# Attention on one Trainium2 core: value products issued two units at a time, row-maximum chunks placed around them

## The chip, the cores and the metric

The kernel runs on one NeuronCore of one Trainium2 chip. The metric is the device time of an execution in microseconds. Engines are named as the profile names them: PE is TensorE (its matrix multiplies; PEld are its weight loads), DVE is VectorE, ACT is ScalarE, POOL is GpSimd, and SP is SyncE, which here issues DMAs.

## What is computed

The reference is a transformer block on `x` of shape (4, 1024, 128), float32. Six modulation rows per batch come from `silu(c) @ wmod`. Then, per batch:

```
h = layernorm(x) * (1 + ca) + sa
Q, K, V = heads(h)                       # 16 heads of 8
scores = Q K^T / sqrt(8) + lam * (tanh(Q) J) tanh(K)^T
probs = softmax(where(causal, -inf, scores))
x = x + ga * ((probs V) Wo^T + bo)
h = layernorm(x) * (1 + cb) + sb
x = x + gb * ffn(h)                      # 8 experts, one per token by argmax(h @ centroids^T)
```

The softmax needs the maximum of each row of scores before the exponentials are taken; the kernel computes those maxima exactly, in a pass of its own.

## The kernel before

**Stages.** After setup and the projections of the first batch comes attention, in 16 groups: 4 batches of 4 groups of 4 heads. Then the tokens, sorted by expert, go through the experts in 46 tiles. The projections of the next batch, and what follows attention for the batch before (output projection, routing, scattering), are steps that are fitted into the groups.

**A group.** Its scores are made transposed, in 12 units: unit u holds 128 keys against one half (512) of the queries, for 4 heads. The causal mask leaves units 0 to 3 with 512, 384, 256 and 128 queries, units 4 to 8 with 512, and units 9 to 11 with 384, 256 and 128. `attention(b, body)` in `pe` (line 1268) goes through units and heads. For each head it issues one bf16 score matmul (line 1285) of 99 rows, in which the row maxima, split into bf16 terms, are subtracted too; units on the diagonal get a second matmul that adds the mask (line 1289). A score lies in one of three PSUM banks (`SB_ = 3`, banks 4 to 6), so `pe.wait_ge(exp_ok, ...)` lets score n + 3 start only after the exp of score n. ScalarE takes the exp into one of four buffers `PT` (`EB = 4`, line 1041).

**Products.** `products(b, g, u)` (line 1246) multiplies the exps of a unit with the values: four float32 matmuls, one for each head, side by side in column strips of 32 (line 1259; a trace has eight instructions for them), into bank 7, which collects half a group: units 0 to 3, then 4 to 11. Before, a list `trail` holds units whose scores are issued; once it is longer than `LAG = 2`, the oldest unit's products are issued. So the products of unit u stand behind the scores of unit u + 2. The list is local to a batch, and at a batch's end the products of the last three units are issued in a row. `evacuate(b, g, half)` (line 1017) on ScalarE copies bank 7 to `OT`, from which SP stores it; it stood behind the exps of unit 5 (first half), of unit 1 of the next group (second half), or behind the batch's last exp.

**Maxima.** The row maxima of later groups are made meanwhile: 22 chunks for each group (`CHUNKS`, line 205), each with a bf16 matmul of plain scores (line 1219, and a mask at line 1224 for narrow ones) into four PSUM banks (0 to 3), a wide chunk taking two of them, and a reduction on VectorE (line 1704 for 640 to 1024 columns of one head, line 1711 for several heads together). "T" turns a group's maxima into a row (line 1207 on PE; four instructions on VectorE), and SP sends that row into the score matmuls' operands. `maximum(...)` in `pe` waits until the bank's last user has been read (`max_used`, `act_used`). In the same sequence, and in the same banks, stand projection steps ("P") and steps on the finished batch ("R", "D").

**What sets the order.** `schedule(prep, post, last)` (line 263) is a planner that runs when the kernel is built. It goes through the 48 slots (a slot is one head's scores) with a clock that grows by `SLOT_COST[i]` and by TensorE's cost of every step placed; a step is placed behind slot i once the sum of VectorE's costs, scaled by `pace`, falls behind the clock less 1400:

```
clock += SLOT_COST[i]
while m < len(seq) and (sum(c[0] for c in cost[:m]) * pace <= clock + LEAD or i == NU * HG - 1):
    clock += cost[m][1]
    slots.append(i)
```

Before, `SLOT_COST` spread the cost of the products evenly: 0.87 ns per column and 70 for the diagonal, for each head's slot.

Of the kernel before, what the change touches and what calls it, by code (L numbers as in the profile page):

```python
# [15 lines left out]
P = 128  # L16
TB = S // P
NT = B * TB
HG = 4
NG = H // HG  # L20
GROUPS = B * NG
HALF = 512
# [24 lines left out]
def build(nc, x, Wq, bq, Wk, bk, Wv, bv, Wo, bo, J, lam, cent, gamma, beta, W1, b1, W2, b2, c, wmod, out):  # L47
    ctx = ExitStack()
    with ctx:
# [149 lines left out]
        UNITS = [(qc, kb) for qc in range(2) for kb in range(4 * qc + 4)]  # L199
        NU = len(UNITS)  # L200
        DIAG = [u for u, (qc, kb) in enumerate(UNITS) if kb >= 4 * qc]
        HALF_END = {max(u for u, (qc, _) in enumerate(UNITS) if qc == q): q for q in range(2)}
        LAG = 2
# [21 lines left out]
                [("m", 1, 0), ("m", 1, 1), ("T", 0, 0)] + [("m", 1, k) for k in range(2, EARLY)]  # L225


        SLOT_COST = [70 * (kb >= 4 * qc) + (HALF - max(0, kb - 4 * qc) * P) * 0.87 for qc, kb in UNITS for h in range(HG)]

# [30 lines left out]
        def schedule(prep, post, last):  # L262
# [3 lines left out]
            for g in range(NG):  # L266
# [11 lines left out]
                for i in range(NU * HG):  # L278
                    clock += SLOT_COST[i]
                    while m < len(seq) and (sum(c[0] for c in cost[:m]) * pace <= clock + LEAD or i == NU * HG - 1):  # L280
# [584 lines left out]
        def _(act):  # L865
# [152 lines left out]
            def evacuate(b, g, half):  # L1018
                act.wait_ge(pv_ok, (b * NG + g) * NU + max(u for u in HALF_END if HALF_END[u] == half) + 1 + EB)

                act.wait_ge(ot_out[half], (b * NG + g + 1) * 16)
                a.activation(OT[:, half, :], PS[:, 7, :], ACT.Copy).then_inc(ot_ok, 1)

            def attention(b, body):
                steps = act_steps(body)
                for g in range(NG):
# [6 lines left out]
                    for u, (qc, kb) in enumerate(UNITS):  # L1033
                        off = max(0, kb - 4 * qc) * P
                        for h in range(HG):
# [9 lines left out]
                            for at, step, ahead in steps.get((g, u), ()):  # L1045
                                if at == h:
                                    step(b + ahead)
                        if u == LAG + 3:
                            evacuate(b, g, 0)
                        if u == LAG - 1 and g:  # L1050
                            evacuate(b, g - 1, 1)
                if body == "last":
                    begin_tiles()
                evacuate(b, NG - 1, 1)

            def begin_tiles():
                act.wait_ge(tiles_ok, 1)
# [49 lines left out]
        def _(pe):  # L1107
# [157 lines left out]
            pe.wait_ge(w_ev, 16)  # L1265
            pe.wait_ge(mod_ok, 1)

            def attention(b, body):
                trail = []
                for g in range(NG):  # L1270
                    gi = b * NG + g
                    todo = BODIES[body][0][g]
                    for u, (qc, kb) in enumerate(UNITS):
# [6 lines left out]
                        for h in range(HG):  # L1280
# [11 lines left out]
                            for i, _, kind, place, ahead, k in [it for it in todo if it[1] == n and it[2] != "D"]:  # L1292
                                maximum(kind, place, k, freed(body, b, i), BANKS[body][i][0],
                                        b + {"P": 1, "R": -1}.get(kind, (g + ahead) // NG), gi + ahead)
                        trail.append((g, u))
                        if len(trail) > LAG:
                            products(b, *trail.pop(0))
                for g, u in trail:
                    products(b, g, u)
            attention(0, "first")  # L1300
            for b in range(1, B - 1):
                attention(b, "middle")
            attention(B - 1, "last")

            def tail(k):
                bank, before = TAIL_BANKS[k]
# [564 lines left out]
```

## Time and profile before

| | |
|---|---|
| time, median of three runs | 765.92 us (765.19 to 767.51) |
| profiled execution, first to last instruction | 763.0 us |
| PE busy, of that span | 676.8 us (89%) |
| PEld | 341.9 us (45%) |
| DVE | 542.5 us (71%) |
| ACT | 500.7 us (66%) |
| POOL | 257.0 us (34%) |
| chain that ended last | PE 53%, DVE 17%, ACT 11%, DMA 6%, issue 6% |

The profile is of one execution; its own time is the span of 763.0 us and what lies before the first and behind the last instruction, so the span stands 2.9 us under the median of the three timed runs. Busy times overlap between engines and don't add up to the span. Matmuls are pipelined: PE's busy time contains the time in which a matmul's results still come out, so a PE busy for 95% of a stretch isn't a PE at its peak, and how long a matmul holds the engine is read from the start of the next one. Where a timeline row says x8 or x24, so many instructions were merged.

### The profile page before, as it was taken

The numbers are of one execution on the slowest core, as the hardware profiler recorded it, in microseconds if no ns is written. First come the engines' busy times: TensorE is split into PE (matmuls) and PEld (weight loads), VectorE is DVE, ScalarE is ACT, GpSimd is POOL, SyncE is SP. The second block draws the span as 40 slices with busy tenths as digits, with TensorE's granted clock in tenths as the row PEclk, the third lists the DMA queues.
The fourth block names the chain that finished last, engine by engine and source line by source line (L and its number), as shares of the span: only waits on it lengthen the run. The fifth ranks groups of instructions, "written<-read, shape, count | busy, mean of one in ns | idle before, by whom it ended". The sixth has DMA issues, their size and how long they took to land.

```text
span 763.0 us, 15337 instructions
## 1 busy us (share of the span) xinstructions
PE 676.8 (89%) x5199; PEld 341.9 (45%) x5199; DVE 542.5 (71%) x1248; ACT 500.7 (66%) x1182; POOL 257.0 (34%) x340
## 2 busy tenths in 40 slices
PE   3668899999999998999999989999998989898793
PEld 2244334333333433444334434343443325888793
DVE  6969766887866787777667878778877802797553
ACT  1422577766768876667877676867576788666572
POOL 2006609200201843513129334120261300456643
PEclk9956899999999999999999999999999999999997
DMA  8377542333321250614304324326131463532510
GB/s 223 138 241 258 201 138 70 127 108 105 119 64 64 71 180 10 202 34 162 119 18 132 120 86 128 115 102 168 38 103 44 169 206 107 164 100 77 157 35 11
DMA packets 56213, 89.88 MB, mean 118 GB/s; under 512 B 11025, under 2 KB 26925, under 8 KB 55880
## 3 DMA queue, kind: packets, MB, share of 16 engines
q1 hardware_dynamic: 50484, 79.01, 33.2%
q0 software_dynamic: 3392, 7.90, 2.9%
q10 hardware_dynamic: 2260, 2.00, 0.9%
q8 instruction: 42, 0.69, 0.4%
q14 instruction: 35, 0.29, 0.1%
HBM read 50.07 MB, written 36.86 MB: 114 GB/s over the span
## 4 chain that ended last, share of the span: by engine, by line
PE 53%; DVE 17%; ACT 11%; DMA 6%; issue 6%; SPq 3%; ACTq 1%; POOL 1%; DVEq 0%; POOLq 0%
PE PS L1259 15%; PE PS L1219 12%; PE PS L1285 11%; ACT arenaA L1041 7%; DVE PS L1704 5%; PE PS L1347 3%; DVE block_max L1711 3%; PE PS L1336 3%; ACT arenaB L958 2%; PE PS L1289 2%; SPq L395 2%; DVE arenaB L1382 2%; PE PS L1224 1%; DMA arenaB<-r_den 1%; DVE arenaA L1382 1%
## 5 line engine op out<-in xcount | busy, mean ns | idle before, releaser
L1041 ACT ACTIVATE arenaA<-PS 128x512 f32<-128x512 f32 (+3 forms) x768 | 332.3, 497 | 142.8 <-PE PS L1289 97.1
L1704 DVE CUSTOM_DVE_ANT_0 PS<-PS,mask 128x1024 f32<-128x1024 f32 (+3 forms) x256 | 261.4, 1035 | 87.9 <-PE PS L1219 84.8
L1285 PE MATMUL PS<-arenaA 99*128 99x512 bf16 (+3 forms) x768 | 221.3, 332 | 14.6 <-ACT arenaA L1041 11.6
L1219 PE MATMUL PS<-arenaA 96*128 96x512 bf16 (+3 forms) x768 | 200.1, 337 | 19.8 <-DVE block_max L1711 7.9
L1285 PEld LDWEIGHTS PS<-arenaA 99*128 99x128 bf16 x768 | 71.5, 97 | 202.1 <-ACT arenaA L1041 143.1
L1259 PE MATMUL PS<-arenaA,Vs 128*9 128x512 f32 (+3 forms) x1536 | 158.3, 488 | 0.0
L1711 DVE TENSOR_REDUCE block_max<-PS 128x8 f32<-128x1024 f32 (+1 forms) x96 | 100.3, 1045 | 29.6 <-PE PS L1224 27.8
L1219 PEld LDWEIGHTS PS<-arenaA 96*128 96x128 bf16 x768 | 66.9, 100 | 84.8 <-DVE maxima L1704 28.2
L1289 PE MATMUL PS<-after,identb 128*128 128x128 bf16 x512 | 104.3, 221 | 0.0
L857 POOL DMA_INDIRECT out_dram<-arenaA x46 | 46.8, 1018 | 79.6 <-DVE arenaA L1382 76.7
L1090 ACT ACTIVATE arenaA<-PS,b1p 128x128 f32<-128x128 f32 x184 | 53.0, 375 | 26.1 <-PE PS L1336 26.0
L1336 PE MATMUL PS<-arenaA 128*128 128x128 f32 x368 | 51.4, 284 | 6.5 <-DVE arenaA L1827 6.4
L1347 PE MATMUL PS<-arenaA 128*128 x368 | 50.1, 281 | 1.8 <-issue 1.8
L1289 PEld LDWEIGHTS PS<-after,identb 128*128 128x128 bf16 x512 | 50.5, 99 | 2.3
L1224 PE MATMUL PS<-identb,after 128*128 128x128 bf16 x256 | 50.9, 227 | 0.0
L1336 PEld LDWEIGHTS PS<-arenaA 128*128 128x128 f32 x368 | 46.1, 197 | 9.8 <-DVE arenaA L1827 9.7
L800 POOL DMA_INDIRECT by_expert<-arenaB,slot x24 | 23.6, 982 | 72.1 <-PE PS L1259 72.1
L1259 PEld LDWEIGHTS PS<-arenaA,Vs 128*9 128x9 f32 x1536 | 24.6, 88 | 51.0 <-ACT arenaA L1041 27.0
L1347 PEld LDWEIGHTS PS<-arenaA 128*128 128x128 f32 x368 | 45.9, 196 | 2.3 <-issue 2.3
L669 POOL TENSOR_TENSOR arenaB<-arenaB 128x1024 f32<-128x1024 f32 x12 | 25.6, 2136 | 55.6 <-ACT arenaB L899 55.6
L1704 DVE DVE_READ_ACCUMULATOR2_ANT maxima<- 128x1 f32 x256 | 35.5, 138 | 0.2
L1827 DVE COPY arenaA<-PS 128x128 f32<-128x128 f32 x46 | 12.9, 282 | 29.4 <-PE PS L1327 29.3
(220 smaller groups left out, 686.9 us busy)
## 6 DMA issues: line engine op xcount, KB each, us to landing
arenaA<-k_parts SPq DMA_DIRECT2D x96, 128.0 KB, 2.7
arenaA<-q_parts SPq DMA_DIRECT2D x93, 128.0 KB, 2.6
o_raw<-OT SPq DMA_DIRECT2D x32, 256.0 KB, 2.0
arenaA<-by_expert SPq DMA_DIRECT2D x31, 192.5 KB, 3.1
q_parts<-arenaB SPq DMA_DIRECT2D x18, 256.0 KB, 3.4
k_parts<-arenaB SPq DMA_DIRECT2D x18, 256.0 KB, 4.3
arenaA<-in_L_ffn_W_dram SPq DMA_DIRECT2D x2, 2048.0 KB, 10.7
w_turned<-arenaA SPq DMA_DIRECT2D x2, 2048.0 KB, 6.9
```

What stands on the lines that cost most here:

```text
L857: g.indirect_dma_start(out_rows, bass.IndirectOffsetOnAxis(ap=XSI[n % NX][:, TOKEN:GATE], axis=0), YS[:, n % U, :], None, bounds_check=B * ...
L1041: a.activation(PT[:, u % EB, h, off:HALF], PS[:, 4 + n % SB_, off:HALF], ACT.Exp).then_inc(exp_ok, 1)
L1090: last = a.activation(HR[:, n % 3, k * P:(k + 1) * P], PS[:, 3 + n % 2, k * P:(k + 1) * P], ACT.Relu, bias=b1p[:, bass.ds(expert[n] * FC + ...
L1219: last = mm(PS[:, place + c0 // HALF, at:at + c1 - c0], SQ(g, h)[0:KROWS, t * P:(t + 1) * P], SK(g, h)[0:KROWS, c0:c1], start=(at == 0), s ...
L1224: last = mm(diag, after[:, :], identb[:, :], start=False, stop=True, skip_group_check=True)
L1259: last = mm(PS[32 * h:32 * h + VW, 7, off:HALF], Vs[:, g, (kb * HG + h) * VW:(kb * HG + h + 1) * VW], PT[:, u % EB, h, off:HALF], start=(k ...
L1285: last = mm(bank[:, off:HALF], SK(g, h)[0:MROWS, kb * P:(kb + 1) * P], SQ(g, h)[0:MROWS, qc * HALF + off:(qc + 1) * HALF], start=True, sto ...
L1289: last = mm(bank[:, off:off + P], identb[:, :], after[:, :], start=False, stop=True, skip_group_check=True)
L1336: last = mm(PS[:, 3 + n % 2, k * P:(k + 1) * P], W1C[n % 3][:, k * P:(k + 1) * P], XT[:, n % 3, :], start=(k == 0), stop=True, skip_group_ ...
L1347: last = mm(PS[:, 6 + n % 2, 0:D], HR[:, n % 3, k * P:(k + 1) * P], W2T[:, bass.ds(expert[n] * FF + k * P, P)], start=(k == 0), stop=(k == ...
L1704: v.tensor_tensor_reduce(out=src, in0=src, in1=mask[:, S - n:S], scale=1.0, scalar=-3e38, op0=ALU.add, op1=ALU.max, accum_out=maxima[:, pl ...
L1711: v.tensor_reduce(block_max[:, place % 2, heads[0]:heads[-1] + 1, t, 0:t + 1], src.rearrange("p h (c q) -> p h c q", q=P), AX.X, ALU.max). ...
```

## The change

Four things change; no instruction is added or removed.

1. `trail` lives through all batches, and its length decides in another way: once it holds four units (`LAG + 2`), which is behind every second unit, the products of the two oldest are issued one after the other. The products of units u - 3 and u - 2 stand behind the scores of unit u, for odd u. Behind the last batch the two units that are left follow at once.
2. `evacuate` moves: first half behind head 1 of unit 6, second half behind head 1 of unit 2 of the next group, across batches too; only the last group's stands at the end.
3. `SLOT_COST` holds the scores alone (0.42 ns per column, 58 for the diagonal), and the first slot of every even unit but unit 0 holds the pair in front of it as one lump: 200 ns and 1.67 ns per column of both units.
4. So `schedule` puts the steps of the maxima elsewhere, with the same costs, `pace` rule and `LEAD` as before.

```diff
@@ -225,7 +225,10 @@
                 [("m", 1, 0), ("m", 1, 1), ("T", 0, 0)] + [("m", 1, k) for k in range(2, EARLY)]
 
 
-        SLOT_COST = [70 * (kb >= 4 * qc) + (HALF - max(0, kb - 4 * qc) * P) * 0.87 for qc, kb in UNITS for h in range(HG)]
+        WIDTH = [HALF - max(0, kb - 4 * qc) * P for qc, kb in UNITS]
+        PAIR_COST = lambda u: 200 + 1.67 * (WIDTH[u - LAG - 2] + WIDTH[u - LAG - 1])
+        SLOT_COST = [58 * (u in DIAG) + WIDTH[u] * 0.42 + (PAIR_COST(u) if h == 0 and u % 2 == 0 and u else 0)
+                     for u in range(NU) for h in range(HG)]
 
 
 
@@ -1045,13 +1048,14 @@
                             for at, step, ahead in steps.get((g, u), ()):
                                 if at == h:
                                     step(b + ahead)
-                        if u == LAG + 3:
-                            evacuate(b, g, 0)
-                        if u == LAG - 1 and g:
-                            evacuate(b, g - 1, 1)
+                            if u == LAG + 4 and h == 1:
+                                evacuate(b, g, 0)
+                            if u == LAG and h == 1 and b * NG + g:
+                                before = b * NG + g - 1
+                                evacuate(before // NG, before % NG, 1)
                 if body == "last":
                     begin_tiles()
-                evacuate(b, NG - 1, 1)
+                    evacuate(b, NG - 1, 1)
 
             def begin_tiles():
                 act.wait_ge(tiles_ok, 1)
@@ -1265,8 +1269,9 @@
             pe.wait_ge(w_ev, 16)
             pe.wait_ge(mod_ok, 1)
 
+            trail = []
+
             def attention(b, body):
-                trail = []
                 for g in range(NG):
                     gi = b * NG + g
                     todo = BODIES[body][0][g]
@@ -1292,15 +1297,16 @@
                             for i, _, kind, place, ahead, k in [it for it in todo if it[1] == n and it[2] != "D"]:
                                 maximum(kind, place, k, freed(body, b, i), BANKS[body][i][0],
                                         b + {"P": 1, "R": -1}.get(kind, (g + ahead) // NG), gi + ahead)
-                        trail.append((g, u))
-                        if len(trail) > LAG:
-                            products(b, *trail.pop(0))
-                for g, u in trail:
-                    products(b, g, u)
+                        trail.append((b, g, u))
+                        if len(trail) == LAG + 2:
+                            products(*trail.pop(0))
+                            products(*trail.pop(0))
             attention(0, "first")
             for b in range(1, B - 1):
                 attention(b, "middle")
             attention(B - 1, "last")
+            for unit in trail:
+                products(*unit)
 
             def tail(k):
                 bank, before = TAIL_BANKS[k]
```

How the instructions stand, from the built programs (lines 1219, 1285 and 1289 of before are 1223, 1290 and 1294 of the change, 1259 is 1263, 1207 is 1211, 1022 and 1041 are 1025 and 1044).

PE, second group of the first batch, around unit 8. Before, the products of unit 5 and the four scores of unit 8, each with its mask (1289); the products of unit 6 come next:

```order
L1259 MATMUL PS<-arenaA,Vs 9x512 x4
L1285 MATMUL PS<-arenaA 128x512
L1289 MATMUL PS<-after,identb 128x128
L1219 MATMUL PS<-arenaA 128x512
L1219 MATMUL PS<-arenaA 128x384
L1285 MATMUL PS<-arenaA 128x512
L1289 MATMUL PS<-after,identb 128x128
L1285 MATMUL PS<-arenaA 128x512
L1289 MATMUL PS<-after,identb 128x128
L1219 MATMUL PS<-arenaA 128x512 x2
L1285 MATMUL PS<-arenaA 128x512
L1289 MATMUL PS<-after,identb 128x128
```

Now, from the last score of unit 7 to the third of unit 8:

```order
L1290 MATMUL PS<-arenaA 128x512
L1263 MATMUL PS<-arenaA,Vs 9x512 x8
L1290 MATMUL PS<-arenaA 128x512
L1294 MATMUL PS<-after,identb 128x128
L1223 MATMUL PS<-arenaA 128x512 x3
L1223 MATMUL PS<-arenaA 128x256
L1223 MATMUL PS<-arenaA 128x512
L1223 MATMUL PS<-arenaA 128x384
L1290 MATMUL PS<-arenaA 128x512
L1294 MATMUL PS<-after,identb 128x128
L1290 MATMUL PS<-arenaA 128x512
```

The products of units 4 and 5 stand together (x8, four for each) ahead of unit 8, and behind unit 8's first score come three chunks (1024, 768 and 896 columns) with no score between them. Before, one chunk of 896 stood there and one of 1024 two scores later.

PE, the same group, units 9 and 10. Before, the end of the masked chunk of four heads, the last score of unit 9, the turning of the maxima (1207), the products of unit 7 and the first score of unit 10:

```order
L1219 MATMUL PS<-arenaA 128x128
L1224 MATMUL PS<-identb,after 128x128
L1285 MATMUL PS<-arenaA 128x384
L1289 MATMUL PS<-after,identb 128x128
L1207 MATMUL PS<-ident,maxima 32x128 x4
L1259 MATMUL PS<-arenaA,Vs 9x512 x4
L1285 MATMUL PS<-arenaA 128x256
L1289 MATMUL PS<-after,identb 128x128
```

Now, the end of the same masked chunk, which stands behind the first score of unit 10, then the turning, a chunk of 640 columns and the second score of unit 10:

```order
L1223 MATMUL PS<-arenaA 128x128
L1228 MATMUL PS<-identb,after 128x128
L1211 MATMUL PS<-ident,maxima 32x128 x4
L1223 MATMUL PS<-arenaA 128x512
L1223 MATMUL PS<-arenaA 128x128
L1290 MATMUL PS<-arenaA 128x256
L1294 MATMUL PS<-after,identb 128x128
```

With a chunk of 640 ahead of the masked one, four steps now stand between the first two scores of unit 10, and no products among them; those of units 6 and 7 are issued together ahead of unit 10.

ACT, from the first batch to the second: exps are 1041, the evacuation 1022, and 929 a step for the next batch's projections. Before:

```order
L1041 ACTIVATE arenaA<-PS 128x256 x4
L1041 ACTIVATE arenaA<-PS 128x128 x4
L1022 ACTIVATE OT<-PS 128x512
L1041 ACTIVATE arenaA<-PS 128x512 x2
L929 ACTIVATE arenaB<-X,lnt 128x128
```

Now, some way into the new batch, from the last exps of unit 1 on:

```order
L1044 ACTIVATE arenaA<-PS 128x384 x2
L932 ACTIVATE arenaB<-X,lnt 128x128
L1044 ACTIVATE arenaA<-PS 128x256 x2
L932 ACTIVATE arenaB<-X,lnt 128x128
L1025 ACTIVATE OT<-PS 128x512
L1044 ACTIVATE arenaA<-PS 128x256 x2
```

The evacuation moved from ahead of the new batch's first exp to behind the second exp of its unit 2. The orders on DVE, POOL and SP are the same as before.

## Rows read from the trace of the kernel before

**Rows 1.** Stages: us, busy PE, PEld, DVE, ACT, POOL; PEclk, DMA share, GB/s.

```profile
82.87:638.10 555.23, 522.99 (x4152) 215.78 (x4150) 400.03 (x799) 403.09 (x923) 172.54 (x239) 1.00 0.34 108
638.10:763.00 124.90, 101.20 (x850) 95.91 (x838) 76.68 (x291) 76.61 (x232) 60.76 (x64) 0.94 0.34 99
```

**Rows 2.** A wait of the stage 82.87 to 638.10: us in total, times, longest.

```profile
PEld PS L1285 <- ACT arenaA L1041: 143.1, 265, 1.3
```

**Rows 3.** The same table, second group of the first batch, two units a row.

```profile
125.42:130.20 4.78, 4.72 (x47) 2.14 (x43) 3.49 (x7) 3.87 (x8) 4.70 (x3) 1.00 0.01 3
130.20:134.17 3.97, 3.97 (x43) 1.75 (x39) 3.07 (x5) 2.59 (x9) 3.89 (x3) 1.00 0.58 182
134.17:138.83 4.66, 4.66 (x43) 2.11 (x39) 3.58 (x6) 3.88 (x8) 4.50 (x3) 1.00 0.73 242
138.83:144.46 5.63, 5.63 (x37) 1.55 (x34) 5.12 (x11) 5.20 (x11) 0.17 (x1) 1.00 0.56 186
144.46:150.41 5.95, 5.95 (x59) 2.65 (x55) 4.91 (x12) 3.93 (x8) 0.00 (x0) 1.00 0.01 3
150.41:155.67 5.26, 4.83 (x48) 2.09 (x45) 4.01 (x9) 2.10 (x8) 0.00 (x0) 1.00 0.04 8
```

**Rows 4.** Timeline of PE, units 6 and 7 of that group: start, us.

```profile
140.44 0.39 PE L1285 MATMUL PS<-arenaA 99*128 99x512 bf16 x1
140.76 1.04 PE L1259 MATMUL PS<-arenaA,Vs 128*9 128x512 f32 x8
141.74 0.39 PE L1285 MATMUL PS<-arenaA 99*128 99x512 bf16 x1
141.96 0.60 PE L1219 MATMUL PS<-arenaA 96*128 96x512 bf16 x2
142.40 0.60 PE L1285 MATMUL PS<-arenaA 99*128 99x512 bf16 x2
```

**Rows 5.** Timeline of PE, a block of 384 columns, and a batch's end.

```profile
154.91 0.83 PE L1259 MATMUL PS<-arenaA,Vs 128*9 128x384 f32 x8
155.67 0.39 PE L1285 MATMUL PS<-arenaA 99*128 99x512 bf16 x1
...
218.48 1.48 PE L1259 MATMUL PS<-arenaA,Vs 128*9 128x384 f32 x24
219.90 0.39 PE L1285 MATMUL PS<-arenaA 99*128 99x512 bf16 x1
```

**Rows 6.** Timeline of ACT, that group, and the batch's end.

```profile
139.76 2.10 ACT L1041 ACTIVATE arenaA<-PS 128x512 f32<-128x512 f32 x4
142.16 2.23 ACT L1041 ACTIVATE arenaA<-PS 128x512 f32<-128x512 f32 x4 [0.31 <-PE PS L1285]
...
220.03 0.60 ACT L1022 ACTIVATE OT<-PS 128x512 f32<-128x512 f32 x1 [2.66 <-PE PS L1259]
```

**Rows 7.** Timeline of DVE, that group: chunks, and the turning of the maxima.

```profile
142.75 1.23 DVE L1704 CUSTOM_DVE_ANT_0 PS<-PS,mask 128x1024 f32<-128x1024 f32 x1 [0.51 <-PE PS L1219]
...
148.53 0.83 DVE L1704 CUSTOM_DVE_ANT_0 PS<-PS,mask 128x640 f32<-128x640 f32 x1 [0.47 <-PE PS L1219]
...
150.87 0.30 DVE L1382 TENSOR_TENSOR mrow<-PS,mrow 32x128 bf16<-32x128 f32 x1
...
153.24 0.96 DVE L1711 TENSOR_REDUCE block_max<-PS 128x6 f32<-128x768 f32 x1 [0.75 <-PE PS L1224]
```

**Rows 8.** Timeline of PE, the same group: a chunk issued, a chunk that waited.

```profile
147.90 0.43 PE L1219 MATMUL PS<-arenaA 96*128 96x512 bf16 x2
...
154.25 0.39 PE L1219 MATMUL PS<-arenaA 96*128 96x512 bf16 x1 [0.43 <-DVE block_max L1711]
```

**Rows 9.** Busy time by group, columns as in rows 1: two groups, and the last.

```profile
219.90:261.90 42.00, 39.60 (x273) 16.30 (x270) 26.63 (x52) 35.04 (x72) 13.60 (x7) 1.00 0.24 69
261.90:296.30 34.40, 32.37 (x268) 13.78 (x264) 28.58 (x55) 21.76 (x50) 17.76 (x29) 1.00 0.38 126
...
612.10:638.10 26.00, 23.41 (x196) 7.34 (x192) 0.00 (x0) 20.66 (x51) 0.00 (x0) 1.00 0.40 135
```

## The prediction

> **What bounds the kernel now.** I read the busy time by stage first. The stage between 82.87 and 638.10 us holds all 16 groups (555 of the 763 us span); in it TensorE is busy for 94%, VectorE 72%, ScalarE 73%, and TensorE's granted clock is 1.00, its upper level of 2.4 GHz [rows 1]. The waits of that stage come next: the weight loads of score matmuls stood 143 us behind exps, 265 times [rows 2], in pieces of at most 1.3. So TensorE leads by little, and it is tied to both others at short distance: three score banks to ScalarE, four banks (two wide chunks) to VectorE. The table of one plain group in six stretches of two units shows this best [rows 3]: TensorE fills all six, but VectorE is busy 5.12 of 5.63 us in the fourth and 4.91 of 5.95 in the fifth, and ScalarE 5.20 of 5.63 in the fourth. Where three engines are that full together, the order of the work decides.
>
> **What the change removes.** A block of products of one unit (512 columns a head) takes 0.98 us until the next score starts, and TensorE was idle 0.10 us before it (the score at 140.44 streams for 0.22) [rows 4]. A block of 384 columns takes 0.76, and the three blocks joined at a batch's end, 768 columns together, 1.42 [rows 5]. So 128 columns cost 0.22, and each block 0.10 to enter and 0.10 to leave. There are 192 units; before, the last three of each batch were joined, so 184 blocks; now 95 (96 pairs, the last two joined). 89 x 0.2 = **18 us** of TensorE's time goes. Joined blocks are what the row at 218.48 shows, so this part I don't doubt.
>
> The Trainium skill (Perfetto Trace Analysis, Identifying the Most-Contended Engine) says to work on the engine with the highest occupancy, and also that TensorE's matmul busy share is no good measure of how near its peak it is. By its first half the whole 18 us would show; the waits of [rows 2] side with the second.
>
> **What it adds: the stretches worked out.** I walk the same plain group in the new order, from the end of one pair to the end of the next, with the rules that the rows show. A score of 512 takes 0.22 (141.74 to 141.96), a chunk of 1024 takes 0.44, other sizes go by their columns, 0.055 per 128, and so do the 128 of a mask [rows 4]. The exp starts 0.42 after its score (141.74 to 142.16) [rows 4, 6]. Four exps take 2.10, so 0.5 each and 0.1 at the end [rows 6]; score n+3 needs exp n. VectorE begins a chunk 0.36 after its last column (the chunk issued at 147.90, 0.28 long, is reduced from 148.53), and a bank comes back 0.05 after the reduction (153.24 + 0.96, TensorE on at 154.25) [rows 7, 8]. A pair of two full units takes 8 x 0.22 + 0.2 = 1.96.
>
> - Units 0, 1: one chunk, so ScalarE sets the pace. The first exp starts at 0.5 (the diagonal's matmul adds 0.07); the last score needs the fifth exp, at 3.0; with it 3.2, and products of 384 columns, 0.86: 4.1 (before 4.78).
> - Units 2, 3: TensorE's own work 1.1 + 1.15 + 1.74 = 4.0. The third chunk waits for the first's banks, some 0.5, and the evacuation of the products, now behind the second exp of unit 2 (0.60 long [rows 6]), puts off the exps after it by about 0.3: 4.8 (before 3.97).
> - Units 4, 5: five chunks, three of them behind the first score. The third finds no bank: 0.36 + 1.23 + 0.05 after the first one's last column, less the 0.33 of the second: **1.3 us** in which no score can be issued, as scores stand behind it in TensorE's queue. Own work 1.76 + 2.4 + 0.86 = 5.0: 6.4 (before 4.66).
> - Units 6, 7: the last score needs the fifth exp: 0.42 + 5 x 0.5 + 0.1, and 0.5 for the evacuation, 3.5; 0.22; the pair 1.96: 5.7 (before 5.63). Three banks hold 1.5 us of exps, the pair lasts 1.96, so ScalarE runs dry in it.
> - Units 8, 9: again three chunks behind the first score, 1.3 us, and after it the exps are late by another 0.4. Own work 5.6: 7.3 (before 5.95).
> - Units 10, 11: VectorE bounds. Its 640, 512 and the turning of the maxima took 2.64 us end to end (148.53 to 151.17); another 640 and a 768 add 0.83 + 0.96 [rows 7]. The first starts at 0.8, so the last chunk's banks come at 5.3; 0.57 to issue it and the pair 1.74: 7.6 (before 5.26). Before, blocks of one unit stood between these chunks, and VectorE worked beside them; now it works off a lump and then sees a pair.
>
> Sum 35.9 against 30.25 [rows 3]: **+5.6 us** in a plain group, the saved 0.2 per join already in it. Bounds for the term: if VectorE had a bank ready each time, the same walk gives 4.1 + 4.3 + 5.0 + 5.7 + 5.6 + 5.3 = 30.0, no change; if no other work ever covers a wait, 5.6 in every group with chunks. I take the upper end for plain groups because the waits follow from reduction lengths in the rows.
>
> Over the stage: five groups are plain or nearly so (the second to fourth of the first batch, the last of the two middle ones); some had waits of their own, so +5 each: 25. Seven hold steps on finished batches, 34.4 us (the one from 261.90) against 30.25 [rows 3, 9]; part of that 4 us of other TensorE work now falls inside the lumps, where it fills the wait for a bank: half, +3 each: 21. Three hold the projections of the next batch, 42 us long [rows 9], some 8 us of such work (42.0 less 34.4), of which several steps stand in the longest lump: +1.5 each: 4.5. The last group has no chunks and is ScalarE's (20.66 of 26.00) [rows 9]: 0. Carrying products across the three batch ends spares a joined block before the next scores (1.42 [rows 5]; ScalarE idle 2.66 there [rows 6]); most comes back later as a pair, so -0.7 each: -2. Sum **+48.5**.
>
> Queues besides: the evacuation of a batch's last half comes some 4.5 us later (two units and an exp), and with it the store, the denominators' load and 13 loads on SP's queue behind them. The step that reads the denominators moves back by about a unit too, and the loads serve a group that is some 60 us away: I cost this at 0, at most 3 us in each batch but the first. The maxima's row is finished 4.5 us ahead of the next group's first score now (151.17 to 155.67 [rows 5, 7]) and 7.6 - 3.5 = 4.1 in the new order; its send fitted into 4.5, so at most a few tenths a group, inside the range.
>
> The profiled execution's span is 763.0; the median of the three times is 765.9, 2.9 more, which I keep: 763.0 + 48.5 + 2.9 = **814 us**.
>
> **Rivals.** (a) *Faster*: VectorE keeps up. Place: the third chunk of a lump. The price of its wait decides: once the waits of a group stay under the 1.1 us that it saves (18 / 16), the join wins; in full that is 766 - 18 - 2 = 746. For it: TensorE is busy 94%. Against it: 4 banks and reductions of 1.23 us. (b) *Even*: the lower bound above, scores short by the three banks and VectorE covered; 766 - 2, or up to 780 with a few of the waits. For it: VectorE is only 72% busy over the stage. (c) *Clock*: the new waits let TensorE's granted clock fall. It is 1.00 in this stage and 0.94 in the last one, where TensorE waits more [rows 1]; at 0.94, 555 us would grow by up to 35, so 849. Against it: the last group, TensorE waiting on exps throughout, ran at 1.00 [rows 9]. (d) That it doesn't do what it says: the pair would fall apart if its second unit waited for exps; but two units of scores lie between, so every exp it needs is done. I give that nothing.
>
> The Trainium skill (TensorE: Matmul & The Clock Gate, A second HAM failure mode: psum-queue depth-cycling) tells of short idle times between groups of matmuls that let the clock go back and forth between its two levels. That is (c); the trace shows no such thing at 612 to 638 us, and 849 would be the time.
>
> **Chances.** Forecast 0.70 (790 to 840: the seven groups' +3 between 0 and 5.6, the plain ones' 5 between 3 and 6); (a) 0.10; (b) 0.12; (c) 0.08. 0.3%, about what a measurement of this kernel can tell, is 2.3 us. Faster 0.12 (case (a) and a little of (b)), the same 0.04, slower 0.84. The range 768 to 846 leaves out (a), the lower part of (b) and most of (c).
>
> **What would show it.** Right: blocks of 16 product matmuls; their lines' count unchanged; score and chunk lines of TensorE waiting for VectorE by tens of us more than now; ScalarE and VectorE both idle longer with unchanged busy time; a plain group of 35 to 37 us, with units 10 and 11 over 7; groups with projections near 42 to 44. Wrong: a plain group under 31 us, or third chunks that start without a wait; then VectorE had emptied its banks and my walk starts each lump too late. A granted clock under 1.00 between 83 us and the last score would point to (c).

## The result, and the profile after

The changed kernel takes 853.96 us (median of 6 runs, 850.48 to 865.09), the kernel before beside it 765.42: ratio 1.1156, 95% interval 1.1124 to 1.1188. It is slower, as forecast, but by 88.5 us where 48.5 were forecast. The profiled execution's span is 850.3 us, 87.3 more than before. Attention (from 82.45 to 724.18 us) grew by 86.5 of these, the rest of the program by less than 1. The slowest of the six, 865.09 us at the lowest granted clock (0.938), is a slow run; the median of the other five is 852.05.

First the busy times of the whole execution. Then waits in attention (us in total, times, longest): ScalarE's for scores with a mask, the scores' for exps, and the chunks' for VectorE's banks. A PEld row is a wait of a weight load, behind which matmuls may still run; a PE row is time in which TensorE itself stood.

```profile
PE 702.1 (83%) x5199; PEld 353.1 (42%) x5199; DVE 538.7 (63%) x1248; ACT 495.9 (58%) x1182; POOL 256.3 (30%) x340
```

```profile
ACT arenaA L1044 <- PE PS L1294: 165.2, 123, 6.8
PEld PS L1290 <- ACT arenaA L1044: 128.8, 306, 1.9
PEld PS L1223 <- DVE maxima L1710: 47.0, 78, 1.6
PE PS L1290 <- ACT arenaA L1044: 31.6, 63, 1.6
PEld PS L1223 <- DVE block_max L1717: 26.7, 30, 1.5
PE PS L1223 <- DVE maxima L1710: 20.5, 44, 1.2
PE PS L1223 <- DVE block_max L1717: 16.9, 26, 1.1
```

The same waits before (the scores' weight loads stand in [rows 2]):

```profile
ACT arenaA L1041 <- PE PS L1289: 97.1, 118, 2.7
PEld PS L1219 <- DVE maxima L1704: 20.8, 45, 1.1
PEld PS L1219 <- DVE block_max L1711: 12.3, 19, 1.2
PE PS L1285 <- ACT arenaA L1041: 11.6, 27, 1.1
PE PS L1219 <- DVE block_max L1711: 6.0, 11, 0.8
PE PS L1219 <- DVE maxima L1704: 4.3, 14, 0.5
```

So the weight loads of the chunks waited 74 instead of 33 us for a bank, and TensorE itself stood 37 instead of 10 us for one. The scores' weight loads waited 14 us less for exps, but TensorE itself stood 32 instead of 12 us for them. ScalarE waited 165 instead of 97 us for the scores with a mask, and VectorE 154 instead of 78 us for the chunks of one head. So each of the three engines waits longer for another. The stage by windows (columns as in [rows 1]): the six stretches of the plain group of [rows 3], then a group with projections (the one at 219.90 in [rows 9]), one with steps on a finished batch (261.90 there), the same steps twice (326.14 and 495.80, third group of the second and third batch), the last group, and the whole stage.

```profile
128.76:132.84 4.08, 3.81 (x38) 1.49 (x34) 0.89 (x2) 3.59 (x8) 4.00 (x3) 1.00 0.00 0
132.84:137.66 4.82, 4.59 (x45) 2.08 (x41) 2.94 (x5) 2.65 (x10) 4.66 (x4) 1.00 0.34 106
137.66:144.10 6.44, 5.35 (x46) 2.43 (x43) 5.15 (x7) 3.97 (x8) 5.76 (x3) 1.00 0.64 208
144.10:149.95 5.85, 5.17 (x35) 1.54 (x31) 3.93 (x8) 4.73 (x10) 0.00 (x0) 1.00 0.59 179
149.95:157.41 7.46, 6.11 (x45) 2.12 (x41) 4.77 (x9) 3.71 (x8) 0.00 (x0) 1.00 0.00 1
157.41:165.01 7.60, 6.36 (x66) 3.00 (x62) 6.34 (x13) 2.10 (x8) 0.00 (x0) 1.00 0.03 6
239.74:287.42 47.68, 40.65 (x288) 17.32 (x285) 27.35 (x52) 34.46 (x72) 12.46 (x6) 1.00 0.22 66
287.42:326.14 38.72, 33.69 (x268) 14.54 (x265) 27.83 (x54) 21.53 (x50) 18.88 (x30) 1.00 0.32 106
326.14:370.02 43.88, 37.33 (x277) 16.07 (x273) 26.80 (x59) 25.31 (x61) 15.69 (x28) 0.92 0.30 92
495.80:537.59 41.79, 34.62 (x277) 15.20 (x273) 26.59 (x59) 25.12 (x61) 15.69 (x28) 1.00 0.31 97
696.89:724.18 27.29, 24.00 (x196) 7.83 (x192) 0.81 (x3) 20.93 (x51) 0.69 (x1) 1.00 0.39 131
82.45:724.18 641.73, 547.76 (x4152) 227.16 (x4150) 395.14 (x799) 398.64 (x923) 172.41 (x239) 0.98 0.29 93
```

VectorE and ScalarE do the same work as before (395 and 399 us, 400 and 403 in [rows 1]), so the 86.5 us are no work of theirs. The plain group is 36.25 us long, 30.25 before. Its third stretch shows the lump; TensorE's timeline there (start, us; in brackets the idle time before a row and what ended it):

```profile
136.04 1.69 PE L1263 MATMUL PS<-arenaA,Vs 128*9 128x512 f32 x16
137.66 0.39 PE L1290 MATMUL PS<-arenaA 99*128 99x512 bf16 x1
...
138.44 0.49 PE L1223 MATMUL PS<-arenaA 96*128 96x512 bf16 x2
139.92 0.55 PE L1223 MATMUL PS<-arenaA 96*128 96x512 bf16 x2 [0.99 <-DVE block_max L1717]
140.31 0.81 PE L1290 MATMUL PS<-arenaA 99*128 99x512 bf16 x3
...
143.33 0.84 PE L1263 MATMUL PS<-arenaA,Vs 128*9 128x256 f32 x16
```

One score goes out behind the pair, then two chunks (the first of them, with its mask, left out above), and the third finds no bank: TensorE idles 0.99 us, and the next scores stand behind it. Meanwhile both other engines had run dry, VectorE during the pair and ScalarE during the pair and again during the lump:

```profile
138.64 1.23 DVE L1717 TENSOR_REDUCE block_max<-PS 128x8 f32<-128x1024 f32 x1 [2.03 <-PE PS L1228]
```

```profile
138.09 0.60 ACT L1044 ACTIVATE arenaA<-PS 128x512 f32<-128x512 f32 x1 [1.67 <-PE PS L1290]
140.73 3.54 ACT L1044 ACTIVATE arenaA<-PS 128x512 f32<-128x512 f32 x7 [2.04 <-PE PS L1290]
```

By kind of group, from the first score of a group to the first of the next, summed over the trace, and against the kernel before (the forecast had -2 for batch ends besides):

| | five plain | three with projections | seven with steps on a finished batch | last |
|---|---|---|---|---|
| forecast | +25 | +4.5 | +21 | 0 |
| the change | +26.4 | +15.2 | +43.6 | +1.4 |
| pairs and carry alone (first run below) | +2.5 | +7.3 | +15.3 | +1.4 |
| lumps alone (second run) | +20.6 | +12.8 | +22.6 | 0.0 |

Plain groups came as worked out. The other ten lost as much as plain ones, about 5 us each, and in the seven a lower granted clock took some more.

### The profile page after: what moved, and what is told of

Read it like the earlier page. It is cut to its first block, busy times and chain, and to the rows that moved or that the text cites. A ratio compares the mean times of both kernels' runs of the same rounds, so it can differ in the third digit from the quotient of the medians.

```text
span 850.3 us, 15337 instructions
## 1 busy us (share of the span) xinstructions
PE 702.1 (83%) x5199; PEld 353.1 (42%) x5199; DVE 538.7 (63%) x1248; ACT 495.9 (58%) x1182; POOL 256.3 (30%) x340
## 4 chain that ended last, share of the span: by engine, by line
PE 50%; DVE 17%; ACT 16%; issue 9%; POOL 3%; DMA 3%; SPq 1%; ACTq 0%; DVEq 0%; POOLq 0%
PE PS L1263 16%; ACT arenaA L1044 12%; PE PS L1290 10%; PE PS L1223 10%; DVE PS L1710 4%; PE PS L1342 4%; DVE block_max L1717 4%; PE PS L1353 4%; PE PS L1294 2%; DMA q_parts<-arenaB 2%; DVE arenaB L1388 1%; POOL arenaA L701 1%; ACT arenaB L961 1%; POOL arenaA L693 1%; PE PS L1228 1%
## 5 line engine op out<-in xcount | busy, mean ns | idle before, releaser
L1290 PE MATMUL PS<-arenaA 99*128 99x512 bf16 (+3 forms) x768 | 227.1, 335 | 41.6 <-ACT arenaA L1044 31.6
L1223 PE MATMUL PS<-arenaA 96*128 96x512 bf16 (+3 forms) x768 | 196.7, 342 | 54.7 <-DVE maxima L1710 22.6
L1290 PEld LDWEIGHTS PS<-arenaA 99*128 99x128 bf16 x768 | 74.0, 97 | 204.1 <-ACT arenaA L1044 128.8
L1263 PE MATMUL PS<-arenaA,Vs 128*9 128x512 f32 (+3 forms) x1536 | 145.8, 499 | 0.0
L1223 PEld LDWEIGHTS PS<-arenaA 96*128 96x128 bf16 x768 | 65.1, 100 | 134.2 <-DVE maxima L1710 54.4
L1294 PE MATMUL PS<-after,identb 128*128 128x128 bf16 x512 | 108.6, 224 | 0.0
L1263 PEld LDWEIGHTS PS<-arenaA,Vs 128*9 128x9 f32 x1536 | 33.0, 90 | 73.2 <-issue 42.0
```

The costliest lines, as they stand in the source:

```text
L1223: last = mm(PS[:, place + c0 // HALF, at:at + c1 - c0], SQ(g, h)[0:KROWS, t * P:(t + 1) * P], SK(g, h)[0:KROWS, c0:c1], start=(at == 0), s ...
L1263: last = mm(PS[32 * h:32 * h + VW, 7, off:HALF], Vs[:, g, (kb * HG + h) * VW:(kb * HG + h + 1) * VW], PT[:, u % EB, h, off:HALF], start=(k ...
L1290: last = mm(bank[:, off:HALF], SK(g, h)[0:MROWS, kb * P:(kb + 1) * P], SQ(g, h)[0:MROWS, qc * HALF + off:(qc + 1) * HALF], start=True, sto ...
L1294: last = mm(bank[:, off:off + P], identb[:, :], after[:, :], start=False, stop=True, skip_group_check=True)
```

## The experiments

**Pairs without lumps.** The change, with the slot costs of the kernel before.

```diff
-        SLOT_COST = [58 * (u in DIAG) + WIDTH[u] * 0.42 + (PAIR_COST(u) if h == 0 and u % 2 == 0 and u else 0)
-                     for u in range(NU) for h in range(HG)]
+        SLOT_COST = [70 * (kb >= 4 * qc) + (HALF - max(0, kb - 4 * qc) * P) * 0.87 for qc, kb in UNITS for h in range(HG)]
```

> Pairs of product blocks and the carry across batches as in the change, but the maxima and the other steps in the slots of the kernel before (one or two behind a score, no lumps). Theory L (the time goes into lumps: the third chunk of a lump finds no bank, and projections and steps on finished batches that stand in lumps add their own turns on VectorE and ScalarE): the lumps' waits go, a plain group comes back to 30 to 32 us, total 765 to 790. Rival P (the pairs themselves: 1.96 us without a score, three score banks hold 1.5 us of exps, ScalarE runs dry in each): the loss stays, plain group 34 or more, total 820 to 850.

795.89 us, 1.0419 (1.0386 to 1.0452): between the two. The plain group is 31.17 us, inside what L said, but the total is above it: pairs and carry cost 31 us (26.5 in attention in the profiled execution, the shortest of the four), most of it in the groups with other steps. 8.0 us of that lie in the last batch's first group. There VectorE waits 2.63 us for the load of the denominators (until 535.91), TensorE stands 1.70 behind it (until 537.97), and from 539.9 the granted clock is at its lower level for a time (0.88 over the group).

**Lumps without pairs.** The same lines the other way round, in the kernel before.

> The kernel before (single product blocks, no carry) with only the slot costs of the change, so the same lumps stand behind every second unit. Theory L: the banks still run out in each lump; plain group 33 to 36, total 810 to 850. Rival P: without pairs the time stays near the kernel before, 765 to 780.

821.32 us, 1.0751 (1.0728 to 1.0774), plain group 34.41: as L said. 56 us of lumps and 31 of pairs with carry make 87, the change 88.5: the two parts add up, though by kind of group less closely (table above). In this run the waits are hardly filled where other work stands: 4.1 us a plain group, 4.3 with projections (3.8 in the second and third of these; the first begins with attention, whose start lies 0.95 us earlier in this run), 3.2 with steps on a finished batch.

**Projections and other steps out of the lumps.**

```diff
                     while m < len(seq) and (sum(c[0] for c in cost[:m]) * pace <= clock + LEAD or i == NU * HG - 1):
+                        if i < NU * HG - 1 and slots and slots[-1] == i and seq[m][0] in ("P", "R"):
+                            break
```

> The change, but a projection or a step on a finished batch may not be put in a slot that already holds something; it opens the next slot (so a score stands before it). The five plain groups keep their order and are the control: 36 to 38 us each as in the change. Theory L, with these steps in the lumps as the cause of the ten other groups' excess (+58.7 us where 25.5 were forecast): they give back 15 to 30, total 824 to 840. Rival C (the excess is TensorE's granted clock, which fell six times in the stage of the change): nothing comes back unless the falls go, 848 to 860. Rival W (the steps are work that nothing hides wherever they stand): also 848 to 860, with falls or without.

855.18 us, 1.1171 (1.1141 to 1.1200). The control held (36.25 us); nothing came back in the total. In its profiled execution the granted clock fell ten times in attention, in the change's six times. A projection group without any fall went from 47.68 to 47.21, so where in a lump these steps stand is worth about half a microsecond in such a group. Part of my theory L, that the steps themselves stretch the lumps, fell here.

**Lumps ahead of the pair.**

```diff
-                     ... (PAIR_COST(u) if h == 0 and u % 2 == 0 and u else 0)
+                     ... (PAIR_COST(u + 1) if h == 2 and u % 2 else 0)
```

> The change with the lumps ahead of each pair (behind the third score of the odd unit) instead of behind the first score after it. Theory L: VectorE now reduces the last chunks of a lump while TensorE runs the pair (1.4 to 2.0 us), so the third chunk's wait and the idle of VectorE in the pair shrink: plain group 32 to 34, total 790 to 820. Rival P: the pair still keeps scores from ScalarE, total 840 to 860.

880.54 us, 1.1502 (1.1464 to 1.1540): both theories missed. A plain group (the first batch's third) took 38.92 us at a mean granted clock of 0.96, and over the whole span the clock was 0.918, against 0.956 in the change. The clock fell 19 times in attention, against six. The fourth group, in which it did not fall, took 37.69 us, and 37.54 in the change: moving the lump ahead of the pair does not help by itself, and the falls go with much of the rest. What holds the order up besides was not followed further.

**Short reductions.** First only the chunks of one head, 640 to 1024 columns, in the change and in the kernel before; then every chunk but the 4 x 128.

```diff
-                    v.tensor_tensor_reduce(out=src, in0=src, in1=mask[:, S - n:S], scale=1.0, ...
+                    v.tensor_tensor_reduce(out=src[:, 0:n // 2], in0=src[:, 0:n // 2], in1=mask[:, S - n:S - n // 2], scale=1.0, ...
```

> The change, with the reduction of every chunk of 640 to 1024 columns of one head taken over its first half only (it leaves out half of those columns; TensorE's chunks are unchanged). 16 of 22 chunks give their banks back 0.3 to 0.5 us earlier, 6 to 7 us less of VectorE in a group. Theory L (a lump waits for VectorE's banks): plain group 30 to 33 instead of 36 to 37.5, total 770 to 805. Rival P (the pairs, or TensorE's own length of a lump, keep scores from ScalarE; VectorE only follows): plain group 35 or more, total 830 to 855.

> Control: the kernel before with the same shortened reductions (half of the columns of the 640 to 1024 chunks left out). Its scores wait mostly for exps, its chunks for banks little (some 40 us in all): 730 to 755. If theory L holds, the change and this kernel come within 50 us of each other with short reductions, against 88 with whole ones; by rival P the distance stays 80 to 95.

833.61 us, 1.0894 (1.0866 to 1.0923), plain group 35.21, as rival P said; and 756.05, 0.9875 (0.9850 to 0.9901), 1 us above what was expected: 78 us apart, just under P's 80 to 95. But this run tested less than I thought: the lump above begins with a chunk of two heads, which stayed whole, and its third chunk waited as before. Hence the next pair:

```diff
-                                    src.rearrange("p h (c q) -> p h c q", q=P), AX.X, ALU.max).then_inc(max_used, 1)
+                                    src.rearrange("p h (c q) -> p h c q", q=P)[:, :, :, 0:P // 2 if t else P], AX.X, ALU.max).then_inc(max_used, 1)
```

> The change with every chunk's reduction shortened to half of its columns (21 of 22 chunks; the one of 4 x 128 stays whole), as the run before shortened only those of one head and the first chunk of the costliest lump (2 x 512) was not among them. It leaves out half of the columns of the maxima. Theory L (lumps wait for VectorE's banks): the 1.3 us of the third chunk fall to 0.7 or less; a plain group 32 to 34, total 780 to 815. Rival T (the lumps cost by their own length on TensorE and by the scores that stand behind them, whatever VectorE takes; the pairs likewise): plain group 35 or more, total 820 to 835.

> Control: the kernel before with the same shortened reductions. 745 to 757. Distance to the change with them: below 60 by theory L, 70 or more by rival T (88.5 with whole reductions).

821.84 us, 1.0756 (1.0727 to 1.0786), and 753.44, 0.9855 (0.9834 to 0.9875): 68.4 apart. The third chunk's idle time is cut in half, and VectorE works 15.32 us in the plain group instead of 24.01, yet the group is only 2.0 us shorter (the control's 0.6, 29.63):

```profile
140.28 0.55 PE L1223 MATMUL PS<-arenaA 96*128 96x512 bf16 x2 [0.46 <-DVE block_max L1717]
```

```profile
129.66:163.94 34.28, 31.02 (x253) 12.68 (x249) 15.32 (x43) 20.74 (x50) 14.42 (x8) 1.00 0.27 86
```

The total is in T's range; the group and the distance lie between the two theories. So some 20 us of the loss hang on the length of VectorE's reductions, and with it on the banks that they hold; L as the only cause is not borne out.

**Short exps**, alone and then together with the short reductions.

```diff
-                            a.activation(PT[:, u % EB, h, off:HALF], PS[:, 4 + n % SB_, off:HALF], ACT.Exp).then_inc(exp_ok, 1)
+                            end = HALF if b * NG + g == 0 else (off + HALF) // 2
+                            a.activation(PT[:, u % EB, h, off:end], PS[:, 4 + n % SB_, off:end], ACT.Exp).then_inc(exp_ok, 1)
```

> The change with exps over half of their columns from the second group on (0.3 instead of 0.5 us each); it leaves out half of the weights, the other half being of earlier units, so the tail after attention may differ and the stage of the 16 groups is compared. Rival S (three score banks: the pairs and lumps cost by the exps that wait): the stage of the change comes within 50 us of that of the control. Theory L: both stages lose 20 to 60 us, and the distance stays 70 to 90.

> Control: the kernel before with the same shortened exps. TensorE's scores waited 143 us for exps in it: stage 20 to 60 us shorter than 555.

> The change with both the short reductions and the short exps (it leaves out half of the columns of the maxima and half of the weights). If the two parts add up, 821.8 + 818.9 - 854 = 787, plain group 31.9. If each engine's wait stood behind the other's (a lump is late for VectorE and ScalarE at once), more comes back together than apart: 775 or less, plain group 30 or less. If TensorE's own order is the rest, 800 or more.

> Control: the kernel before with both. Added up 753.4 + 750.7 - 764.8 = 739. Distance to the change: 48 if the parts add up, below 40 if they stood behind each other, 60 or more if TensorE's order is the rest.

Exps alone: 818.88 us, 1.0686 (1.0631 to 1.0742), and 750.73, 0.9809 (0.9785 to 0.9833); the stages are 611.3 and 542.0 us long, 69 apart, where S had 50 at most and L 70 to 90. The control's stage came only 13 us shorter, not the expected 20 to 60. The distance in the stage was 86.5, so 17 us of it hang on the length of the exps (the three score banks that they hold among other things, which this run does not separate), about as much as on the reductions. S alone is not the cause either. Both: 778.16, 1.0173 (1.0153 to 1.0193), and 734.34, 0.9610 (0.9592 to 0.9629): 43.8 apart, a little closer than the 48 of parts that add up. These operations got shorter, they did not go: in the plain group VectorE still works 15.31 of 24.01 us and ScalarE 13.96 of 20.75. So the half of the loss that stays is no sign by itself of a further cause. In the plain group of [rows 3] the distance went from 6.0 to 2.3 us (31.71, below, against 29.41):

```profile
130.98:162.69 31.71, 29.70 (x252) 12.88 (x249) 15.31 (x43) 13.96 (x50) 14.42 (x8) 1.00 0.29 93
```

The projection groups kept more of theirs: 42.79 against 38.70, 4.1 of 5.7 us. The projections' own work on ScalarE and VectorE stayed whole there (ScalarE 27.16 of 34.46 us in the changed order), so whether the 4.1 hang on that work or on TensorE's order stays open.

**Lumps in the plain groups only.**

```diff
+        SPREAD = [70 * (kb >= 4 * qc) + (HALF - max(0, kb - 4 * qc) * P) * 0.87 for qc, kb in UNITS for h in range(HG)]
...
-                pace = early * (sum(SLOT_COST) + sum(c[1] for c in cost)) / max(1, sum(c[0] for c in cost))
+                slot_cost = SLOT_COST if not last and (g == 3 or g and post is STATS_AT) else SPREAD
+                pace = early * (sum(slot_cost) + sum(c[1] for c in cost)) / max(1, sum(c[0] for c in cost))
...
-                    clock += SLOT_COST[i]
+                    clock += slot_cost[i]
```

> The change with the slot costs of the kernel before in the ten groups that hold projections or steps on finished batches (and in the first and last group), so lumps stand in the five plain groups alone; pairs and carry everywhere. Theory U (lumps cost the ten groups what they cost plain ones, nothing fills their waits, and the granted clock falls there besides): the ten groups come back to their lengths in the run with pairs alone, 805 to 820. Rival F (the forecast's step: other work fills the lumps' waits in those groups, their excess comes from pairs and carry): 830 to 850.

824.25 us, 1.0772 (1.0748 to 1.0796): 4 us above U's range, below F's. By group it is U. The projection group is as long as with pairs and carry alone, 44.49 and 44.48 us, the next one 34.84 and 34.86, and the plain group 36.25 as in the change; the ten groups' excess went from 58.8 to 29.0 us, against 22.6 with pairs and carry alone. Where the ten groups are longer than there, it goes with the granted clock: the same steps in the same order at two levels, first this run, second the run with pairs and carry alone:

```profile
318.80:359.89 41.09, 36.88 (x276) 16.39 (x273) 26.93 (x59) 25.24 (x61) 15.71 (x28) 0.92 0.33 98
```

```profile
303.24:341.10 37.86, 33.64 (x277) 15.14 (x273) 26.94 (x59) 25.23 (x61) 15.66 (x28) 1.00 0.35 107
```

**Short pairs only**, in the kernel before:

```diff
-                        if len(trail) > LAG:
+                        while len(trail) > LAG and u not in (0, LAG + 2):
```

> The kernel before with only two pairs in a group: units 2 and 3 (384 columns together) and units 10 and 11 (384), no lumps, no carry across batches. Such a pair takes 0.86 us, less than the 1.5 us of exps that three score banks hold. Theory J (a join is worth 0.2 us, and the loss of the run with pairs alone comes from the long pairs, 1.5 to 2.0 us, in which no score is issued): 32 joins less the three that were joined before, 6 us less, 757 to 761. Rival K (TensorE's join saves nothing because ScalarE or VectorE ends the stretch, and a product kept back by one unit costs the exps after it): 763 to 772.

766.84 us, 1.0015 (1.0000 to 1.0029): in the total as rival K said. The plain group of [rows 3] went from 30.25 to 30.12, and the five plain ones by 0.16 on the mean (from 0.35 less to 0.03 more) where two joins spare TensorE 0.4; the groups with other steps gained nothing. Most of the total's loss in this trace stands in one place that K does not speak of: the last batch's second group is 1.5 us longer, and the granted clock fell in it (at 571.4).

**The carry alone**, with the change's lines for it (those of `trail` are left out here), in the kernel before; then the carry and the short pairs together, with the steps of the last batch placed later.

```diff
-                        if u == LAG - 1 and g:
-                            evacuate(b, g - 1, 1)
+                        if u == LAG - 1 and b * NG + g:
+                            last = b * NG + g - 1
+                            evacuate(last // NG, last % NG, 1)
```

> The kernel before with only the carry of the last products across batches: 0 to 3 us less (0.7 forecast for each of three batch ends), 762 to 766. Rival: the later evacuation and its store and loads are late for their users, 767 to 772.

767.32 us, 1.0023 (1.0007 to 1.0039): no gain. Each batch's last group got 0.65 us shorter, the next one's start 0.35 longer, and the last batch's first group 37.46 us instead of 33.58. There VectorE waits twice for the denominators' loads, 1.95 us each (until 520.88 and until 536.50), and TensorE behind the second; right behind TensorE's wait, from 538.3, the granted clock was at its lower level for a time. The second wait, on VectorE and on TensorE:

```profile
536.50 1.22 DVE L1384 TENSOR_TENSOR arenaB<-arenaB 128x1024 f32<-128x1024 f32 x1 [1.95 <-DMA arenaB<-r_den]
537.87 1.66 PE L1168 MATMUL PS<-WOG,arenaB 128*128 128x128 f32 x8 [1.73 <-DVE arenaB L1384]
```

```diff
-        POST_LAST = {0: ((10, "D", "denominators"), (24, "D", "attended"), (26, "R", "O0"), (27, "D", "stats_x0"), (28, "R", "O1"),
-                         (29, "D", "stats_x1")),
+        POST_LAST = {0: ((10, "D", "denominators"), (27, "D", "attended"), (29, "R", "O0"), (30, "D", "stats_x0"), (31, "R", "O1"),
+                         (32, "D", "stats_x1")),
```

> The kernel before with the two short pairs of a group and the carry, and in the last batch the steps from the normalisation by the denominators to the first statistics three places later in the planner's sequence. If the late load of the denominators was what the carry cost (2.8 us in the last batch's first group), 760 to 764; otherwise 765 to 769.

766.75 us, 1.0024 (1.0008 to 1.0041): that group came back to 34.92 us, but the next one grew by 2.0, with a fall of the granted clock in it (at 572.0), and the total did not go under the kernel before. No part of the change gained in any run.

## Why the prediction was right in direction and wrong in size

- **The plain group: right, stretch by stretch.** 4.1, 4.8, 6.4, 5.7, 7.3, 7.6 stood in the walk; the rows have 4.08, 4.82, 6.44, 5.85, 7.46, 7.60. Inside the third it is a little less exact: its terms, 5.0 and 1.3, add up to 6.3, and the third chunk's 1.3 us are 1.15 from the end of the chunk before it (138.44 and 0.33 for 768 columns) to 139.92, 0.99 by the profile's own ends. VectorE and ScalarE ran dry as said, with unchanged busy time. Five plain groups: +26.4 for +25.
- **The step that failed: what the change costs the ten other groups.** The prediction has "part of that 4 us of other TensorE work now falls inside the lumps, where it fills the wait for a bank: half, +3 each", and with it +1.5 for projections: 25.5 in all. They cost 58.8 (43.6 instead of 21 for the seven, 15.2 instead of 4.5 for the three): 33 of the 38 us missed. The two runs with one part each show two errors in it. First, the filling: lumps alone cost these groups 35.4 us, 4.3 in a projection group and 3.2 in the others against 4.1 in a plain one, so about a fourth is filled at best, not half. Second, a term that was not there: pairs and carry alone cost them 22.6 us, 2.3 each (1.6 without the last batch's first group, in which the clock fell and VectorE waited for a load that the forecast had put at 0), against 0.5 in a plain one; the forecast had walked the pairs through a plain group only. 35.4 and 22.6 make 58.0. Taking the lumps out of the ten groups gave back 29.8 us.
- **The upper bound was nearer, in part by luck.** 5.6 us in every group with chunks is 15 x 5.6 = 84 for a measured 86.5. I had the figure and moved away from it on an argument with no row behind it, and my range left that end out. But the 86.5 hold 6 to 10 us of clock, which the bound has no part of.
- **The clock, rival (c): in part.** The granted clock, 1.00 in this stage before [rows 1], is 0.98, with six short falls to 1.2 GHz, all in the groups with steps on a finished batch. The same steps took 43.88 us with two falls (0.92) and 41.79 with none (rows above); between the runs with lumps in plain groups only and with pairs and carry alone, 3.2 us lay between 0.92 and 1.00. By these two pairs of rows a fall costs 1.0 to 1.6 us, and six make an estimated 6 to 10, where the rival had up to 35. TensorE had waited shortly before the two falls in the group from 326.14 (at 331.6 and 365.7):

```profile
329.77 0.34 PE L1290 MATMUL PS<-arenaA 99*128 99x384 bf16 x1 [1.61 <-ACT arenaA L1044]
364.64 0.34 PE L1223 MATMUL PS<-arenaA 96*128 96x384 bf16 x1 [0.85 <-DVE mrow L1388]
```

  The Trainium skill (TensorE: Matmul & The Clock Gate, A second HAM failure mode: psum-queue depth-cycling) describes short idle times between matmul groups that make the clock go back and forth; the trace agrees in part. Five of the six falls come at the end of a wait of TensorE of 0.85 to 1.61 us, or within 2 us behind it. But attention has 31 waits as long as these, the fall at 492.0 has none shortly before it, and the same wait of 1.61 us at the same score of the third batch (499.43) was followed by no fall. So what lets the clock fall is not shown here.
- **The saved joins: right for TensorE, worth little for the end.** The 18 us were TensorE's time; 12.5 of them show in the busy time of the products' line (158.3 to 145.8 us, the clock's falls included). In the run with two short pairs 0.16 of 0.4 us arrived in a plain group on the mean, and nothing in the others.
- **Carry and queues.** The -2 us for batch ends did not come. The queues' 0 held in the change: no wait of VectorE for the denominators stands in its attention, and why is not shown. It did not hold for the parts: 1.95 us twice with the carry alone, and 2.63 with pairs and carry.
- **"Score and chunk lines of TensorE waiting for VectorE by tens of us more"**: the chunks' weight loads by 41 us, TensorE itself by 27. The score matmuls wait for exps, not for VectorE: their weight loads 14 us less than before, TensorE itself 20 us more.

What stays open: why pairs and carry cost groups with other steps three times and more what they cost plain ones (the last batch's first group apart), what lets the clock fall, and what the 4.1 us of a projection group are that neither short reductions nor short exps take away. Runs that name the row for it were not made.

## What to carry to other kernels

Here three engines, each 70 to 95% busy, were tied to each other by a few banks, and joining pieces of work on the fullest one saved its own overhead and starved the other two. In such a kernel, walk one period with every engine's buffers before counting the saving. When such a walk gives a number for the plain period, take it for the others too unless a row shows the work that would fill the wait, and walk one of the others as well: a part that costs little in the plain period (the pairs, 0.5 us) can cost more there (2.3). And when an experiment shortens a suspected operation, make sure that the one instance at the head of the wait is among those shortened.

## What was unexpected of the hardware

The granted clock fell in the middle of attention, and not by the steps alone: in the group from 326.14 it fell twice with TensorE busy for 37.33 of 43.88 us, and in the same steps a batch later, with TensorE busy for 34.62 of 41.79 us, it stayed at 1.00. With another order of the same work the mean over the profiled span went from 0.956 to 0.918. And shortening VectorE's work in a group by 8.7 us (24.01 to 15.32) moved its length by 2.0: the engine with the visible wait at the head of a lump was only one of three that wait for each other.
